# A GLA and mixture-of-experts kernel: loop branches with a marker, GpSimd's expert stage written out, the output bias moved to VectorE

## The chip, the cores and the metric

The kernel runs on one core of one Trainium2 chip. The metric is the device time of one execution in microseconds; the kernel before has a median of 1883.63 us in 3 runs (1876.54 to 1883.89).

## What is computed

Two layers over x of shape (8, 1024, 128), each behind an adaptive layer norm (mod comes from a small product of silu(c)):

```python
h = _layernorm(x) * (1 + ca) + sa
x = x + ga * attn(h)          # H = 8 heads, keys and values of 128
h = _layernorm(x) * (1 + cb) + sb
x = x + gb * ffn(h)

def step(S, qkva):            # attn: gated linear attention, q and k with l2 norm
    q_t, k_t, v_t, a_t = qkva
    S = a_t[..., None] * S + k_t[..., None] * v_t[:, :, None, :]
    o_t = jnp.einsum('bhkv,bhk->bhv', S, q_t)
    return (S, o_t)           # then o @ Wo

gate_scores = x @ Wg + bg     # ffn: top-1 of E = 8 experts, hidden width 512
top1 = jnp.argmax(gate_scores, axis=-1)
h = jax.nn.relu(jnp.einsum('btd,edh->beth', x, W1) + b1[None, :, None, :])
y = jnp.einsum('beth,ehd->betd', h, W2) + b2[None, :, None, :]
```

## The kernel before

**Stages.** After a prologue (all weights are loaded, the modulation rows are worked out) comes the chunk stage: 64 chunks of 128 tokens, each through projections, the attention in 7 levels of doubling reach (`level`, 1 to 6, with level 0 in `own`), the state update, the residual, the second norm, the gate and the place of each token in a table ordered by expert. Then a short plan is made, and the expert stage works on 72 tiles of 128 tokens, each of one expert.

**The order of the chunk stage** is written out by hand, as a list for each engine (PE_ORDER, ACT_ORDER, DVE_ORDER, POOL_ORDER, SP_ORDER); each engine runs its list once a slot, with a lag a step for the chunk it works on. `slots` (L329) writes slots -2 to 3 straight, slots 4 to 61 as a loop on each engine with two slots a turn (29 turns, 28 backward branches, counted by the register ops and branches that stand at L333), and the rest straight. On TensorE a slot begins with level 6 of the chunk before (L533) and ends with the first value projection (L467). Each loop runs on its engine by itself; the engines meet only at semaphores.

**The expert stage** has for each tile n: GpSimd gathers the tile's rows from HBM by an indirect DMA (`gather`, L902), 3 tiles ahead, into a ring of 8 buffers; TensorE transposes them (L634), multiplies by the first weights (L643) and then by the second (L654), and adds the output bias as one more product, a row of ones times the bias row (L656); ScalarE copies the expert's first weights to a fixed place and applies bias and relu (both at L711, a helper's line); VectorE copies the transposed rows (L1191), multiplies the output by gb (L1198) and adds x (L1201); GpSimd scatters the result to HBM (L918). TensorE and ScalarE read the tile's expert number from SBUF into a register (`value_load`). `tiles` (L347) writes 8 tiles straight, 64 as a loop with 8 tiles a turn, and two more steps.

In step n TensorE does the transpose of tile n, the first product of n-1 and the second of n-2. GpSimd in step n gathers tile n+3 and then scatters tile n-2. Since in the loop n is a register, GpSimd first copies the tile's column of row numbers to a buffer at a fixed address (`token_row`, L904), waits for that copy (L905), and gathers with it (L906); the scatter uses the same buffer.

The loads of the prologue count up one semaphore, `weights_in`, and all engines wait for all 21 of them.

Of the kernel before, what the change touches and what calls it, by code (L numbers as in the profile page):

```python
# [6 lines left out]
I32 = mybir.dt.int32  # L7
# [78 lines left out]
def adaln_gla_moe(nc, x, wq, wk, wv, wg, wo, gate_w, gate_b, w1, w2, b2, c, wmod,  # L86
                  ident, level_masks, diag_mask, descending, before, earlier, thresholds, region, tile_no,
                  row_numbers, spare_numbers, rows, slots_table, out):
    with ExitStack() as ctx:
# [13 lines left out]
        b2_sb = sb("b2_sb", [1, E * D])  # L103
# [21 lines left out]
        def twice(name, shape):  # L125
# [68 lines left out]
        token_row = [sb(f"token_row{n}", [P, 1], I32) for n in range(RING)]  # L194
# [4 lines left out]
        tile_h, gated = ([o_sb[:, at + n * P:at + (n + 1) * P] for n in range(2)] for at in (0, 2 * P))  # L199
# [76 lines left out]
        token_row_ready = sem("token_row_ready")  # L276
        tile_w1_ready, tile_h_ready, tile_hid_ready, gated_ready, tile_out_ready = (
            sem(f"{n}_ready") for n in ("tile_w1", "tile_h", "tile_hid", "gated", "tile_out"))
# [49 lines left out]

        def slots(engine, slot):  # L329

            for i in range(FIRST, LOOP[0]):
                slot(i, i % 2)
            with engine.Fori(LOOP[0] // 2, LOOP[1] // 2) as n:  # L333
                for par in range(2):
                    slot(n * 2 + par, par)
            for i in range(LOOP[1], LAST + 1):
                slot(i, i % 2)
# [9 lines left out]
        def tiles(engine, step):  # L347

            for n in range(RING):
                step(n, n)  # L350
            with engine.Fori(1, TILES // RING) as turn:
                for r in range(RING):
                    step(turn * RING + r, r)
            for n in (TILES, TILES + 1):
                step(n, n % RING)
# [18 lines left out]
        def _(sp):  # L374
# [5 lines left out]
                     (gate_b_sb[:, :], gate_b), (desc_sb[:, :], descending), (b2_sb[:, :], b2),  # L380
# [47 lines left out]
        def _(pe):  # L428
# [199 lines left out]
            def tile_step(n, r):  # L628
                if live(n):

                    pe.wait_ge(tile_in[r], turns(n))
                    if third(n):
                        pe.wait_ge(tile_h_ready, n - 1)
                    nc.tensor.transpose(bank_t[r % 2][:, 0:P], ring[r][:, 0:D], ident_sb[:, :]).then_inc(tile_t_done, 1)  # L634
                if live(n - 1):

                    b = (r - 1) % 2
                    pe.wait_ge(tile_w1_ready, n)
                    pe.wait_ge(tile_h_ready, n)
                    if third(n - 1):  # L640
                        pe.wait_ge(tile_hid_ready, n - 2)
                    for f in range(FC):
                        last = mm(bank_hid[b][:, f * P:(f + 1) * P], tile_w1[b][:, f * P:(f + 1) * P], tile_h[b][:, :],  # L643
                                  start=True, stop=True)
                    last.then_inc(tile_hid_done, 1)
                if live(n - 2):

                    expert = pe.value_load(expert_row[0:1, bass.ds(n - 2, 1)], min_val=0, max_val=E - 1)
                    pe.wait_ge(tile_hid_ready, n - 1)
                    if third(n - 2):  # L650
                        pe.wait_ge(gated_ready, n - 3)
                    to = bank_out[r % 2][:, 0:D]
                    for f in range(FC):
                        mm(to, hid[r % 2][:, f, :], w2_sb[:, bass.ds(expert * (FC * D) + f * D, D)],  # L654
                           start=(f == 0), stop=False)
                    mm(to, ones_sb[0:1, :], b2_sb[:, bass.ds(expert * D, D)], start=False,  # L656
                       stop=True).then_inc(tile_y_done, 1)

# [199 lines left out]
        def _(pool):  # L858
# [41 lines left out]
            def gather(n, r):  # L900

                if not isinstance(n, int) or n >= RING:  # L902
                    pool.wait_ge(tile_stored[r], turns(n - RING))
                hold(nc.gpsimd.tensor_copy(token_row[r][:, :], token_rows[:, bass.ds(n, 1)])).then_inc(token_row_ready, 1)  # L904
                pool.wait_ge(token_row_ready, n + 1)  # L905
                hold(nc.gpsimd.indirect_dma_start(ring[r][:, 0:3 * D], None, rows[:, :],  # L906
                                                  offset(token_row[r][:, 0:1]))).then_inc(tile_in[r], 16)
# [3 lines left out]
            def tile_step(n, r):  # L911
                if live(n):
                    gather(n + AHEAD, (r + AHEAD) % RING)
                if live(n - 2):

                    b = (r - 2) % RING
                    pool.wait_ge(tile_out_ready, n - 1)  # L917
                    hold(nc.gpsimd.indirect_dma_start(out[:, :, :].rearrange("b t d -> (b t) d"),  # L918
                                                      offset(token_row[b][:, 0:1]), ring[b][:, 3 * D:4 * D], None,
                                                      bounds_check=last_row, oob_is_err=False)).then_inc(tile_stored[b], 16)  # L920
# [38 lines left out]
            for n in range(AHEAD):  # L959
                gather(n, n)  # L960
            tiles(pool, tile_step)
# [6 lines left out]
        def _(dve):  # L968
# [217 lines left out]
            def tile_step(n, r):  # L1186
# [5 lines left out]
                if live(n - 2):  # L1192

                    row = ring[(r - 2) % RING]
                    dve.wait_ge(tile_y_done, n - 1)
                    if third(n - 2):
                        dve.wait_ge(tile_out_ready, n - 3)
                    v.tensor_tensor(gated[r % 2][:, :], bank_out[r % 2][:, 0:D], row[:, 2 * D:3 * D],  # L1198
# [147 lines left out]
```

## Time and profile before

| what | value |
|---|---|
| median of 3 runs | 1883.63 us (1876.54 to 1883.89) |
| the profiled execution | 1885.82 us |
| its span, first to last instruction | 1884.0 us |
| mean granted TensorE clock | 0.946 |
| TensorE (PE) busy | 1637.3 us, 87% |
| VectorE (DVE) busy | 1247.8 us, 66% |
| ScalarE (ACT) busy | 1064.1 us, 56% |
| GpSimd (POOL) busy | 794.3 us, 42% |

Busy shares are over the whole span, and the stages differ; what bounds one is read from its own stretch. Idle time of an engine is put down to the work or the transfer that ended it, or to "issue" where the profile shows nothing it waited for. Records of the sequencers (register ops, branches, waits) are not counted as busy; their engines carry a q in some views, and PEld is TensorE's weight load.

### The profile page before, as it was taken

To read this page: it belongs to the slowest core of one execution; us is meant where nothing else is said; L and a number is where in the kernel's file an instruction comes from. 1 tells how busy PE (TensorE), PEld (TensorE's weight loads), DVE (VectorE), ACT (ScalarE), POOL (GpSimd) and SP (SyncE) were. 2 spreads that over 40 slices of the span, in tenths; PEclk is the share of its full clock that TensorE was granted. 3 is DMA by queue.
4 is the path that set the end of the run, shared out by engine and by line. 5 is a ranking of instruction groups with operands and counts; after the bars stand their busy time and mean duration, and the time that the engine had idled before them with its cause. 6 is when DMAs were issued, how large, how long until landed. Compare 5 with 4: busy or idle time off the path is not lost. (4 is left out here: it accounts for less than half of the span.)

```text
span 1884.0 us, 86763 instructions
## 1 busy us (share of the span) xinstructions
PE 1637.3 (87%) x34560; PEld 1439.1 (76%) x34561; DVE 1247.8 (66%) x3660; ACT 1064.1 (56%) x2859; POOL 794.3 (42%) x747
## 2 busy tenths in 40 slices
PE   2799899889998999999999999999999998577776
PEld 2688788778877888888888888888888787466675
DVE  3488777777777777777777777777777777322222
ACT  0366566556655656666666666666666565355544
POOL 2144344444334333344443344344444444466665
PEclk8799899999999999999999999999999999699989
DMA  5000000000000000000000000000000000122222
GB/s 183 6 17 17 16 17 17 17 16 15 17 16 17 17 17 17 17 17 17 17 17 17 17 17 17 16 17 17 17 17 17 17 17 14 43 79 75 78 72 62
DMA packets 50509, 53.83 MB, mean 29 GB/s; under 512 B 10701, under 2 KB 43991, under 8 KB 49666
## 3 DMA queue, kind: packets, MB, share of 16 engines
q1 hardware_dynamic: 40994, 29.49, 5.0%
q0 software_dynamic: 9184, 19.03, 3.5%
q8 instruction: 317, 5.19, 1.2%
q14 instruction: 14, 0.11, 0.0%
HBM read 31.18 MB, written 17.83 MB: 26 GB/s over the span
## 5 line engine op out<-in xcount | busy, mean ns | idle before, releaser
L1043 DVE TENSOR_TENSOR qk<-qk,t_prod 128x1024 f32<-128x1024 f32 x384 | 473.1, 1232 | 206.0 <-PE bank_l L533 97.7
L896 POOL DMA_INDIRECT slots_table<-chunk_rows,slot_no x64 | 86.8, 1357 | 589.4 <-DVE slot_no L1159 589.4
L525 PE MATMUL bank_l<-qk 128*32 128x32 f32 x16384 | 192.7, 189 | 11.4 <-DVE qk L1043 8.9
L525 PEld LDWEIGHTS bank_l<-qk 128*32 128x32 f32 x16384 | 166.1, 110 | 47.0 <-issue 23.3
L860 POOL TENSOR_TENSOR rstd<-var_eps,minus_half 128x1 f32<-128x1 f32 x128 | 128.0, 1012 | 172.7 <-DVE var_eps L987 172.7
L881 POOL TENSOR_TENSOR o_pairs<-o_sb 128x512 f32<-128x512 f32 x64 | 115.1, 1798 | 185.0 <-ACT o_sb L711 185.0
L711 ACT ACTIVATE o_sb<-bank_h,rq_norm 128x128 f32<-128x128 f32 x256 | 73.2, 369 | 169.6 <-PE bank_h L559 169.6
L439 PE MATMUL bank_q<-h_t,wq_sb 128*128 128x128 f32 x1024 | 143.8, 284 | 0.5 <-ACT h_t L711 0.5
L711 ACT ACTIVATE scores<-bank_l 32x256 f32<-32x256 f32 (+1 forms) x256 | 95.6, 374 | 83.9 <-PE bank_l L533 81.5
L533 PEld LDWEIGHTS bank_l<-qk 128*64 128x64 f32 x1024 | 45.7, 170 | 121.4 <-issue 121.4
L439 PE MATMUL bank_a<-h_t,wg_sb 128*128 128x128 f32 x1024 | 137.9, 279 | 0.0
L439 PE MATMUL bank_k<-h_t,wk_sb 128*128 128x128 f32 x1024 | 137.7, 278 | 0.0
L711 ACT ACTIVATE o_sb<-bank_y,rq_norm 128x128 f32<-128x128 f32 x256 | 73.2, 369 | 113.6 <-PE bank_y L559 113.6
L439 PEld LDWEIGHTS bank_k<-h_t,wk_sb 128*128 128x128 f32 x1024 | 128.9, 197 | 0.0
L439 PEld LDWEIGHTS bank_q<-h_t,wq_sb 128*128 128x128 f32 x1024 | 126.1, 194 | 2.7 <-ACT h_t L711 0.8
L439 PEld LDWEIGHTS bank_a<-h_t,wg_sb 128*128 128x128 f32 x1024 | 127.2, 195 | 0.0
L860 POOL TENSOR_TENSOR rk_norm<-sumsq,minus_half 128x8 f32<-128x8 f32 x64 | 107.2, 1675 | 30.8 <-DVE sumsq L1076 28.9
L557 PE MATMUL bank_h<-state,qk 128*128 (+1 forms) x512 | 105.9, 289 | 14.5 <-issue 14.3
L711 ACT ACTIVATE qk<-bank_q 128x512 f32<-128x512 f32 x128 | 76.8, 600 | 73.0 <-PE bank_q L439 73.0
L533 PE MATMUL bank_l<-qk 128*64 128x64 f32 x1024 | 55.0, 264 | 72.5 <-issue 72.5
L557 PE MATMUL bank_y<-state,qk 128*128 (+1 forms) x512 | 105.0, 287 | 14.2 <-issue 13.9
L1068 DVE COPY_PREDICATED near<-left_masks,bank_l 128x128 f32<-128x128 int32 x320 | 111.3, 348 | 0.0
(205 smaller groups left out, 4162.8 us busy)
## 6 DMA issues: line engine op xcount, KB each, us to landing
rows<-h_x SPq DMA_DIRECT2D x64, 128.0 KB, 1.8
x_next<-x SPq DMA_DIRECT2D x64, 64.0 KB
x_res<-x SPq DMA_DIRECT2D x64, 64.0 KB, 1.8
rows<-mod_rows SPq DMA_DIRECT2D x64, 64.0 KB, 1.6
w_sb<-w SPq DMA_DIRECT2D x2, 1032.0 KB, 7.3
w_sb<-w SPq DMA_DIRECT2D x2, 1024.0 KB, 9.7
slots_table<-chunk_rows,slot_no POOLq DMA_INDIRECT x64, 3.9
alpha<-rows,token_row POOLq DMA_INDIRECT x39
```

What stands on the lines that cost most here:

```text
L439: last = mm(to[:, h * P:(h + 1) * P], head(w, g * HG + h), tokens, start=True, stop=True)
L525: last = mm(to[at, h * n:(h + 1) * n], k[:, at], moving, start=True, stop=True)
L533: last = mm(to[at:at + m, h // 2 * m:(h // 2 + 1) * m], k[:, 0:m], q[:, m:2 * m], start=True, stop=True)
L557: mm(to[:, at:at + P], head(qds[par], h), state[:, bass.ds(base + h * P, P)], start=True, stop=False)
L711: return nc.scalar.activation(out_, in_, what, **kw)
L860: return nc.gpsimd.tensor_tensor(out_, in_, minus_half[:, 0:in_.shape[1]], ALU.pow)
L881: nc.gpsimd.tensor_tensor(half, o_sb[:, 0:4 * D], o_sb[:, 4 * D:8 * D], ALU.add).then_inc(heads_step[0], 1)
L896: hold(nc.gpsimd.indirect_dma_start(slots_table[:, :].rearrange("r (p one) -> (r p) one", one=1), offset(slot_no[:, 0:1]), chunk_rows[:, 0:1],
L1043: v.tensor_tensor(both_of, both_of, side_products(par, m), ALU.mult).then_inc(queries_ready[l], 1)
L1068: hold(v.copy_predicated(to, mask, src)).then_inc(near_read[l], 1)
```

## The change

There are three parts.

[...]
2. GpSimd's part of the expert stage has no loop: all 72 steps are written out. The column of row numbers is at a fixed address in each, so the copy, its buffer and the wait for it are gone, and gather and scatter take the numbers where they are.
3. The output bias is added by VectorE, from a copy in all 128 partitions (before it lay in one), ahead of the multiply by gb; VectorE reads the expert number for it. TensorE's bias product is gone, and its wait for a free output bank now names VectorE's addition instead of its multiply.

```diff
-        b2_sb = sb("b2_sb", [1, E * D])
+        b2_sb = sb("b2_sb", [P, E * D])
...
+        def loop(engine, first, end):
+            return nc.Fori(first, end, engines=bass.OrderedEngineSet([engine.engine]), hint_back_edge=True)
...
-            with engine.Fori(LOOP[0] // 2, LOOP[1] // 2) as n:
+            with loop(engine, LOOP[0] // 2, LOOP[1] // 2) as n:
...
-            with engine.Fori(1, TILES // RING) as turn:
+            with loop(engine, 1, TILES // RING) as turn:
...
-                     (gate_b_sb[:, :], gate_b), (desc_sb[:, :], descending), (b2_sb[:, :], b2),
+                     (gate_b_sb[:, :], gate_b), (desc_sb[:, :], descending), (b2_sb[:, :], b2.broadcast_to((P, E * D))),
...
-                        pe.wait_ge(gated_ready, n - 3)
+                        pe.wait_ge(biased_ready, n - 3)
...
-                    mm(to, ones_sb[0:1, :], b2_sb[:, bass.ds(expert * D, D)], start=False,
-                       stop=True).then_inc(tile_y_done, 1)
+                    last.then_inc(tile_y_done, 1)
...
-                hold(nc.gpsimd.tensor_copy(token_row[r][:, :], token_rows[:, bass.ds(n, 1)])).then_inc(token_row_ready, 1)
-                pool.wait_ge(token_row_ready, n + 1)
                 hold(nc.gpsimd.indirect_dma_start(ring[r][:, 0:3 * D], None, rows[:, :],
-                                                  offset(token_row[r][:, 0:1]))).then_inc(tile_in[r], 16)
+                                                  offset(token_rows[:, n:n + 1]))).then_inc(tile_in[r], 16)
...
             for n in range(AHEAD):
-                gather(n, n)
-            tiles(pool, tile_step)
+                gather(n)
+            for n in range(TILES):
+                gather(n + AHEAD)
+                if n >= 2:
+                    scatter(n - 2)
+            for n in (TILES - 2, TILES - 1):
+                scatter(n)
...
+                    expert = dve.value_load(expert_row[0:1, bass.ds(n - 2, 1)], min_val=0, max_val=E - 1)
                     dve.wait_ge(tile_y_done, n - 1)
...
-                    v.tensor_tensor(gated[r % 2][:, :], bank_out[r % 2][:, 0:D], row[:, 2 * D:3 * D],
+                    v.tensor_tensor(biased[r % 2][:, :], bank_out[r % 2][:, 0:D], b2_sb[:, bass.ds(expert * D, D)],
+                                    ALU.add).then_inc(biased_ready, 1)
+                    dve.wait_ge(biased_ready, n - 1)
+                    v.tensor_tensor(gated[r % 2][:, :], biased[r % 2][:, :], row[:, 2 * D:3 * D],
                                     ALU.mult).then_inc(gated_ready, 1)
```

TensorE's instructions where the loop of the chunk stage begins, before; the unconditional branch enters the loop, and L533 is level 6:

```order
L587 MATMUL bank_m<-gate_w_sb,h_t 128x8
L467 MATMUL bank_a<-wvo_sb,h_t 128x512
L333 UNCONDITIONAL_BRANCH
L333 ISA
L533 MATMUL bank_l<-qk 64x64 x8
...
L333 REGISTER_ALU
L333 COMPARE_AND_BRANCH
```

The same place in the changed kernel, where the loop stands at L335 and level 6 at L535:

```order
L335 UNCONDITIONAL_BRANCH
L335 BRANCH_PREFETCH_HINT
L335 ISA
L535 MATMUL bank_l<-qk 64x64 x8
...
L335 REGISTER_ALU
L335 COMPARE_AND_BRANCH
```

Nothing moved but the marker, which stands between the entry and the first instruction of a turn; the other engines' loops have it at the same place.

GpSimd's instructions in the expert stage before, a scatter (L918) to a scatter, in the loop; alpha and qk are buffers of the ring:

```order
L918 DMA out<-qk1,token_row7 8192x128 [waits tile_out_ready,weights_in]
L903 ISA
L904 ISA [waits tile_stored5]
L904 COPY token_row5<-token_rows 128x1 [waits weights_in]
L905 REGISTER_ALU
L906 DMA qk0<-rows,token_row5 128x384 [waits token_row_ready,weights_in]
L917 REGISTER_ALU
L918 DMA out<-alpha0,token_row0 8192x128 [waits tile_out_ready,weights_in]
```

GpSimd's instructions at such a place in the changed kernel:

```order
L914 DMA out<-qk1,token_rows 8192x128 [waits tile_out_ready,weights_in]
L905 DMA qk0<-rows,token_rows 128x384 [waits tile_stored4,weights_in]
L914 DMA out<-qk1,token_rows 8192x128 [waits tile_out_ready,weights_in]
L905 DMA qk0<-rows,token_rows 128x384 [waits tile_stored5,weights_in]
L914 DMA out<-alpha0,token_rows 8192x128 [waits tile_out_ready,weights_in]
```

The copy, the register work and the wait for the copy are gone; gather and scatter alternate with nothing between them.

VectorE's instructions of a tile step in the expert stage, before:

```order
L1191 COPY o_sb<-bank_q 128x128 [waits tile_hid_done,tile_t_done]
L1198 TENSOR_TENSOR o_sb<-bank_y,alpha0 128x128 [waits tile_out_ready,tile_y_done]
L1201 TENSOR_TENSOR alpha0<-o_sb,alpha0 128x128 [waits gated_ready]
L1188 REGISTER_ALU
L1191 COPY o_sb<-bank_m 128x128 [waits tile_hid_done,tile_t_done]
```

And in the changed kernel:

```order
L1192 COPY o_sb<-bank_q 128x128 [waits tile_hid_done,tile_t_done]
L1196 ISA
L1196 TENSOR_LOAD expert_row
L1196 ISA x2
L1200 ISA [waits tile_out_ready,tile_y_done]
L1200 TENSOR_TENSOR o_sb<-bank_k,b2_sb 128x128
L1203 TENSOR_TENSOR o_sb<-o_sb,alpha1 128x128 [waits biased_ready]
L1206 TENSOR_TENSOR alpha1<-o_sb,alpha1 128x128 [waits gated_ready]
L1189 REGISTER_ALU
```

The read of the expert number stands between the copy of the transposed rows and the wait for TensorE's product, and the addition of the bias ahead of the multiply.

## Rows read from the trace of the kernel before

**Rows 1.** The page's costliest groups: busy, mean ns, idle time before and its releaser

```profile
L533 PE MATMUL bank_l<-qk 128*64 128x64 f32 x1024 | 55.0, 264 | 72.5 <-issue 72.5
```

**Rows 2.** Timeline of TensorE in the chunk loop: start us, us, what, idle before

```profile
835.14 1.12 PE L533 MATMUL bank_l<-qk 128*64 128x64 f32 x16 [2.36 <-issue]
...
858.31 0.69 PE L533 MATMUL bank_l<-qk 128*64 128x64 f32 x16
...
882.74 1.12 PE L533 MATMUL bank_l<-qk 128*64 128x64 f32 x16 [2.45 <-issue]
```

**Rows 3.** Branches of both loops: ns min/median/max, first and last start

```profile
L333 POOLq COMPARE_BRANCH  x29: 40/53/58, 195.5 to 1548.2; - x29
...
L333 PEldq COMPARE_BRANCH  x29: 76/3608/3863, 200.1 to 1551.6; - x29
...
L333 DVEq COMPARE_BRANCH  x29: 50/56/67, 201.3 to 1552.5; - x29
...
L351 PEldq COMPARE_BRANCH  x8: 79/218/255, 1677.4 to 1868.0; - x8
```

**Rows 4.** Windows of TensorE: stretch, us, busy (matmuls), clock, DMA share, GB/s

```profile
835.00:838.00 3.00, 2.86 (x56) 0.50 0.02 5
...
858.00:861.00 3.00, 3.00 (x114) 1.00 0.05 15
```

**Rows 5.** Windows: stretch, us, busy PE, PEld, DVE, ACT, POOL, clock, DMA

```profile
176.15:1530.95 1354.80, 1237.70 (x28953) 1088.05 (x28952) 1016.11 (x2969) 817.50 (x2186) 543.79 (x448) 0.96 0.06 17
1530.95:1574.61 43.66, 42.64 (x1036) 37.57 (x1035) 35.38 (x104) 29.20 (x80) 18.89 (x15) 1.00 0.06 17
1638.71:1874.44 235.73, 189.87 (x1327) 165.16 (x1326) 59.69 (x210) 122.77 (x348) 153.70 (x208) 0.97 0.25 75
```

**Rows 6.** Timeline of TensorE, where it waits for VectorE

```profile
191.48 0.73 PE L525 MATMUL bank_l<-qk 128*32 128x16 f32 x64 [1.80 <-DVE qk L1043]
...
388.93 0.72 PE L525 MATMUL bank_l<-qk 128*32 128x16 f32 x64 [1.04 <-DVE qk L1043]
```

**Rows 7.** Timeline of GpSimd in the expert stage

```profile
1702.43 1.02 POOL L918 DMA_INDIRECT out<-alpha,token_row  x1 [0.30 <-issue]
1703.42 0.23 POOL L904 COPY token_row<-token_rows 128x1 int32 x1
1704.45 1.01 POOL L906 DMA_INDIRECT alpha<-rows,token_row  x1 [0.81 <-POOL token_row L904]
1705.77 1.02 POOL L918 DMA_INDIRECT out<-qk,token_row  x1 [0.30 <-issue]
...
1712.86 1.00 POOL L906 DMA_INDIRECT alpha<-rows,token_row  x1 [2.44 <-issue]
...
1822.88 0.99 POOL L906 DMA_INDIRECT alpha<-rows,token_row  x1 [3.29 <-issue]
```

**Rows 8.** Timeline of one expert tile: TensorE's first and last product, VectorE's multiply

```profile
1859.65 0.33 PE L634 MATMUL bank_q<-ident_sb,qk 128*128 128x128 f32 x1 [0.80 <-DMA qk<-rows,token_row]
...
1861.80 0.48 PE L656 MATMUL bank_k<-b_sb,ones_sb 1*128 x2
...
1862.64 0.29 DVE L1198 TENSOR_TENSOR o_sb<-bank_k,alpha 128x128 f32<-128x128 f32 x1 [2.33 <-PE bank_k L656]
```

**Rows 9.** The chain that ended last, at the expert stage's head: start us, us, what

```profile
1627.74 3.01 DMA alpha<-rows,token_row
...
1636.64 0.58 PE bank_y L656 x2
...
1637.91 0.80 issue
```

**Rows 10.** ScalarE's reads of the expert number: ns min/median/max

```profile
L833 ACTq TENSOR_LOAD <-expert_row x72: 272/278/484, 1620.8 to 1864.4; - x72
```

**Rows 11.** VectorE's first work on the timeline; DMA over 0 to 25 us, 40 slices

```profile
16.52 0.37 DVE L1243 TENSOR_REDUCE own_token<-diag_sb 128x32 f32<-128x128 int32 x1 [16.52 <-DMA spare_sb<-spare_numbers]
...
GB/s 0 0 25 129 98 123 275 366 368 341 229 301 334 347 367 420 413 406 400 319 274 170 67 122 285 381 357 409 409 395 406 419 433 421 436 423 436 408 419 223
```

More of the change, by code:

```diff
@@ L193, in adaln_gla_moe @@
         token_rows = sb("token_rows", [P, TILES + AHEAD], I32)
-        token_row = [sb(f"token_row{n}", [P, 1], I32) for n in range(RING)]
         ring = [buf[:, at:at + 4 * D] for buf in (*alphas, *qks) for at in (0, 4 * D)]
         tile_w1 = [buf[:, 0:EXPERT_W] for buf in kds]
-        tile_h, gated = ([o_sb[:, at + n * P:at + (n + 1) * P] for n in range(2)] for at in (0, 2 * P))
+        tile_h, gated, biased = ([o_sb[:, at + n * P:at + (n + 1) * P] for n in range(2)] for at in (0, 2 * P, 4 * P))
         hid = [q_sq[:, n * F:(n + 1) * F].rearrange("p (f t) -> p f t", f=FC) for n in range(2)]
@@ L275, in adaln_gla_moe @@
         token_rows_ready = sem("token_rows_ready")
-        token_row_ready = sem("token_row_ready")
-        tile_w1_ready, tile_h_ready, tile_hid_ready, gated_ready, tile_out_ready = (
-            sem(f"{n}_ready") for n in ("tile_w1", "tile_h", "tile_hid", "gated", "tile_out"))
+        tile_w1_ready, tile_h_ready, tile_hid_ready, biased_ready, gated_ready, tile_out_ready = (
+            sem(f"{n}_ready") for n in ("tile_w1", "tile_h", "tile_hid", "biased", "gated", "tile_out"))
         state_ready = sem("state_ready")
@@ L650, in tile_step @@
                     if third(n - 2):
-                        pe.wait_ge(gated_ready, n - 3)
+                        pe.wait_ge(biased_ready, n - 3)
                     to = bank_out[r % 2][:, 0:D]
                     for f in range(FC):
-                        mm(to, hid[r % 2][:, f, :], w2_sb[:, bass.ds(expert * (FC * D) + f * D, D)],
-                           start=(f == 0), stop=False)
-                    mm(to, ones_sb[0:1, :], b2_sb[:, bass.ds(expert * D, D)], start=False,
-                       stop=True).then_inc(tile_y_done, 1)
+                        last = mm(to, hid[r % 2][:, f, :], w2_sb[:, bass.ds(expert * (FC * D) + f * D, D)],
+                                  start=(f == 0), stop=(f == FC - 1))
+                    last.then_inc(tile_y_done, 1)
             pe.wait_ge(weights_in, 16 * NW)
@@ L898, in route, with gather, scatter @@
                                                   None)).then_inc(slots_stored, 16)
-            def gather(n, r):
-                if not isinstance(n, int) or n >= RING:
+            def gather(n):
+                r = n % RING
+                if n >= RING:
                     pool.wait_ge(tile_stored[r], turns(n - RING))
-                hold(nc.gpsimd.tensor_copy(token_row[r][:, :], token_rows[:, bass.ds(n, 1)])).then_inc(token_row_ready, 1)
-                pool.wait_ge(token_row_ready, n + 1)
                 hold(nc.gpsimd.indirect_dma_start(ring[r][:, 0:3 * D], None, rows[:, :],
-                                                  offset(token_row[r][:, 0:1]))).then_inc(tile_in[r], 16)
+                                                  offset(token_rows[:, n:n + 1]))).then_inc(tile_in[r], 16)
             last_row = pool.to_reg(B * T - 1)
[L911 to L920, printed above, removed]
+            def scatter(n):
+                r = n % RING
+                pool.wait_ge(tile_out_ready, n + 1)
+                hold(nc.gpsimd.indirect_dma_start(out[:, :, :].rearrange("b t d -> (b t) d"),
+                                                  offset(token_rows[:, n:n + 1]), ring[r][:, 3 * D:4 * D], None,
+                                                  bounds_check=last_row, oob_is_err=False)).then_inc(tile_stored[r], 16)
             def slot(i, turn):
```

## The prediction

> **What bounds the kernel now.** I read the page's costliest groups first, then the timeline at the places they point to, then the windows by stage.
>
> The span has two stages. From 57 us to about 1600 us runs the loop over 64 chunks, and there TensorE is the bound: between 1530.95 and 1574.61, two chunk slots with no loop branch in them, it is busy 42.64 of 43.66 us [rows 5]. From 1625 us to the end run the 72 expert tiles.
>
> In the chunk stage one thing is odd. The group of level 6 (L533), first in a slot, stands after 72.5 us of idle time whose end the profile puts down to nothing ("issue") [rows 1]. On the timeline it is one gap of 2.36 us before the group at 835.14, none at 858.31, and one of 2.45 us at 882.74: every second slot, where the loop that holds two slots jumps back [rows 2]. The branch itself shows why. After the gap the granted clock is 0.50, the lower of the two levels: 56 matmuls start in 3 us there, against 114 in the same place of a slot without a gap [rows 4].
>
> In the expert stage GpSimd is the bound. Its operations follow one another with a fixed rhythm: scatter, copy of one column of row numbers, 0.81 us idle while it waits for that copy, gather, 0.30 us idle, scatter; from 1702.43 to 1705.77 that is 3.34 us a tile [rows 7]. TensorE needs from 1859.65 to 1862.28, 2.63 us, and had waited for a gather before that; VectorE is idle 2.33 us before its multiply [rows 8].
>
> **Part 1: the marker on the chunk loop.** From the level 6 group at 176.15 to the one at 1530.95 there are 56 slots and 28 backward branches in 1354.80 us, so 48.39 us a pair [rows 5]. A pair without a branch took 43.66 us [rows 5]; the slot from 858.31 to 882.74, inside the loop, is 24.43 less its gap of 2.45, or 21.98, which makes 43.96 [rows 2]. I take 43.8: 4.59 us a pair, 128.5 us in all. Of it 72.5 us are the gaps [rows 1], some 38 us the slow clock (two slots' excess over 43.8 and the gap is 1.3 to 1.5 us in the ordinary pair), and the rest lies in a few disturbed pairs. In some of these TensorE waits 1.80 or 1.04 us for VectorE [rows 6], which the marker does not cure, so I leave 7 us and count **-121.5 us**. With the gap gone TensorE's own work is next, not another engine: VectorE is busy 35.4 of 43.66 us there, ScalarE 29.2 [rows 5].
>
> If the jump target is what the sequencer has fetched ahead, then on the last turn it is the fall-through that is missing. No row shows that; the two sides are nothing (not taken cost 0.076 us) and one whole branch of 3.6 us [rows 3]. I take the latter, with its clock, as **+3.7 us** once. The other engines' branches cost 0.06 us [rows 3] and have nothing to give; the marker is one more sequencer instruction a turn on each, of the order of that branch, on engines that wait for TensorE: nothing, and 28 x 0.06 = 1.7 us on TensorE if it isn't run ahead of.
>
> [...]
>
> **Part 2: GpSimd written out.** The copy and its wait go. The scatter after a gather stands 0.30 us behind it, since nothing but issue lies between; I expect the gather to follow the scatter likewise. A tile is then 1.00 + 0.30 + 1.02 + 0.30 = 2.62 us [rows 7]. The 0.81 us could instead belong to the gather itself; then 1.00 + 0.81 + 1.02 + 0.30 = 3.13 us, only the copy's own 0.2 gained. I take 2.62, because the idle time is put down to the copy. Two gathers waited 2.44 and 3.29 us in place of 0.81 [rows 7]; nothing tells why, so their 4.1 us stay. From the first scatter at 1638.71 to the seventieth at 1874.44 it took 235.73 us [rows 5]; now 69 x 2.62 + 4.1 = 184.9: **-50.8 us**.
>
> Does something else come due before 2.62 us? TensorE: 2.63 less the bias multiply of 0.48 is 2.15 us [rows 8], clear of it by 0.47. The ring: a gather's rows land 3.01 us after its start [rows 9], TensorE's step takes 2.15, VectorE's three operations about 0.95, the wait to the scatter 0.80 [rows 9], the scatter and a gap 1.32: 8.2 us, and four tiles have 10.5. Both have slack at full clock. At the lower clock TensorE would need 4.3 us a tile and become the bound, but the clock was at 0.97 in this stage [rows 5], and the idle times in it now get shorter. These two slacks are why I count all of the 0.72 us.
>
> The gathers at the head come 1.3 us apart, where copy and wait made it 1.0 + 0.2 + 0.8 = 2.0, and the first 0.3 us sooner without the copy; three of them carry the first scatter, so it gains 0.3 + 2 x 0.65 = 1.6 us. Its chain also loses the 0.58 us of the bias multiply [rows 9] and gains an addition of 0.33: **-1.9 us**.
>
> **Part 3: the bias.** The multiply leaves TensorE and is hidden already, as above. VectorE gains an addition of 0.29 us like the multiply [rows 8] with a wait of 0.04, and one read of the expert number, 0.28 us on ScalarE [rows 10], both in 2.3 us of idle time: nothing. TensorE's wait for a free output bank now names the addition, which comes ahead of the multiply: nothing. In the prologue the bias is read by 128 partitions, 512 KB instead of 4. All work waits for these loads until 16.52 us, while they flow at 300 to 420 GB/s [rows 11]: 0.508 MB by 0.37 is **+1.4 us**, between 0 (if another load ends last) and 1.9 (by 0.27, as in the slower slices ahead of 13 us).
>
> [...]
>
> **Sum.** 1885.8 (the profiled execution; its span is 1884.0) - 121.5 + 3.7 - 50.8 - 1.9 + 1.4 = 1716.7. That execution lies 2.2 us above the median of 1883.6, so 1714.5, say **1715 us**.
>
> **The rivals.**
> A: the marker changes nothing on TensorE. For it: no row shows a marked branch. Against: the cost is a fetch by all signs (only the longest body pays it). 1715 + 121.5 - 3.7 = 1833 us.
> B: the marker hides part: half of the gap, with the clock falling as before, leaves 28 x (1.3 + 1.4) = 76 us, or 1791; a quarter of the gap and half of the clock's price, 1753.
> C: GpSimd's tile is longer than 2.62. One VectorE operation in its way each tile, 69 x 0.29 = 20 us, gives 1735; the whole 0.81 left before the gather, 69 x 0.51 = 35 us, gives 1750.
> D, slower than before: the marker drops what was fetched in order, so each turn pays one more fetch at its head, and the branch still pays its own. With gap and clock that is 28 x 4.6 = 129 us on top of A: 1833 + 129 = 1962. It beats the expert stage's gain of 52 us from 1.9 us a turn on. Against it: the other engines' bodies need no fetch, and TensorE's goes on in order after the marker.
>
> **How the numbers follow.** Forecast 0.58, A 0.11, B 0.10, C 0.17, D 0.04. The range: down to 1695 if the exit costs nothing (-3.7), the two long waits go (-4.1), the disturbed pairs are clean (-7) and a slot is a tenth shorter than I took; up to 1765 it holds C whole and the milder half of B. Outside are A, D and the worse half of B, 0.20. Measuring this kernel can tell about 0.5% from no change, 9 us: all but D are faster by more. Faster 0.95, same 0.01, slower 0.04.
>
> **What would show it.** TensorE's branch in the chunk loop near 0.2 us, no idle time before level 6, clock 1.00 throughout and 43.8 us a pair: part 1. About 3 us of idle time on TensorE right after the last turn: the exit. Gathers and scatters 0.30 us apart, 2.62 us a tile, TensorE still waiting for gathers: part 2. VectorE's first work at 17.9 us: part 3. I am wrong if the branch still takes 3.6 us (A), if the gap before the gather stays near 0.8 or the DMAs grow (C), or if TensorE, ScalarE or VectorE no longer waits in the expert stage.

## The result and the profile after

| | time, us | ratio to the kernel before |
|---|---|---|
| before, 8 runs | 1881.09 (1876.54 to 1885.26) | |
| changed, 8 runs | 1795.39 (1791.88 to 1801.06) | 0.9547 [0.953, 0.9564] |
| forecast | 1715 (1695 to 1765) | |

The change saves 86 us, 4.5%. The forecast had 169, so the result lies 30 us above the top of its range. The profiled execution has a span of 1798.1 us. Cut where [rows 5] cut the kernel before, it shows where the difference lies. In the windows of the changed kernel the columns after the stretch are its length, busy time (and count) of PE, PEld, DVE, ACT and POOL, granted clock, DMA share and GB/s:

```profile
178.16:1435.24 1257.08, 1196.99 (x28954) 1053.72 (x28953) 1018.03 (x2969) 817.55 (x2186) 543.74 (x448) 1.00 0.06 18
1545.57:1787.17 241.60, 175.01 (x1172) 166.76 (x1170) 74.81 (x275) 119.18 (x344) 137.22 (x138) 0.84 0.25 73
```

| stretch | before | after | difference | forecast |
|---|---|---|---|---|
| start to the loop's 1st level-6 group | 176.15 | 178.16 | +2.0 | +1.4 |
| 56 slots of the loop | 1354.80 | 1257.08 | -97.7 | -121.5 |
| to the first scatter | 107.76 | 110.33 | +2.6 | +1.8 |
| to the seventieth scatter | 235.73 | 241.60 | +5.9 | -50.8 |
| to the end | 9.56 | 10.93 | +1.4 | 0 |
| span | 1884.0 | 1798.1 | -85.9 | -169.1 |

Two thirds of the miss (56.7 of 83.2 us) is the expert stage, which became no shorter at all; most of the rest (23.8) is the loop over slots.

**The loop over slots.** The marker is `hint_back_edge=True` in the diff; in the trace it is one sequencer instruction more at the head of each turn, of 36 ns on TensorE and 31 to 39 ns on the other engines (medians). TensorE's branch and marker in the changed kernel (ns min/median/max, first and last start), against 3608 ns in [rows 3]:

```profile
L335 PEldq BRANCH_PREFETCH_HINT  x29: 36/36/52, 154.9 to 1412.1; - x29
L335 PEldq COMPARE_BRANCH  x29: 87/376/407, 202.1 to 1455.9; - x29
```

The timeline of TensorE in the changed kernel (start us, us, line, operation, out<-in, count, idle before), just behind one jump and behind the last turn:

```profile
831.62 1.10 PE L469 MATMUL bank_a<-wvo_sb,h_t 128*128 128x512 f32 x2
832.65 0.69 PE L535 MATMUL bank_l<-qk 128*64 128x64 f32 x16
...
834.17 0.34 PE L500 MATMUL bank_l<-qk 128*32 128x16 f32 x21
835.07 0.56 PE L500 MATMUL bank_l<-qk 128*32 128x16 f32 x43 [0.56 <-issue]
...
1457.16 0.69 PE L535 MATMUL bank_l<-qk 128*64 128x64 f32 x16
1457.78 0.41 PE L481 MATMUL bank_m<-k_sq,selectors 128*32 128x128 f32 x3
1460.12 0.53 PE L481 MATMUL bank_m<-k_sq,selectors 128*32 128x128 f32 x11 [1.94 <-issue]
```

Against [rows 2], nothing stands idle before level 6 (L535) any more, and the granted clock is 1.00 over the whole loop. But a shorter stall has appeared behind the jump, inside the group of level 0 (L500), and the profile shows nothing that TensorE waits for there. Over the 56 slots it adds up to 15.3 us, by the costliest groups of that stretch:

```profile
L500 PE MATMUL bank_l<-qk 128*32 128x16 f32 x3584 | 46.4, 185 | 15.3 <-issue 15.3
```

At the exit the same kind of stall costs 1.94 us, and the granted clock is 0.61 from 1460.12 to 1463.00 behind it.

**The expert stage.** This is the timeline of one stall there. GpSimd (POOL) is at L905 (gather) and L914 (scatter); ScalarE's relu is q_sq at L711; L645 is the first product, L656 the second, L1200 the addition of the bias:

```profile
1649.82 1.91 PE L645 MATMUL bank_a<-o_sb,qk 128*128 128x128 f32 x8
...
1651.11 0.97 POOL L905 DMA_INDIRECT qk<-rows,token_rows  x1 [0.30 <-DVE qk L1206]
...
1651.53 1.25 PE L656 MATMUL bank_y<-w_sb,q_sq 128*128 x8
1652.38 1.02 POOL L914 DMA_INDIRECT out<-qk,token_rows  x1 [0.30 <-issue]
...
1652.72 1.06 PE L645 MATMUL bank_h<-o_sb,qk 128*128 128x128 f32 x8
1653.70 0.97 POOL L905 DMA_INDIRECT qk<-rows,token_rows  x1 [0.30 <-issue]
1655.76 1.14 ACT L711 ACTIVATE q_sq<-bank_a,qk 128x128 f32<-128x128 f32 x4 [5.42 <-remote]
1655.91 0.29 DVE L1200 TENSOR_TENSOR o_sb<-bank_y,b_sb 128x128 f32<-128x128 f32 x1 [4.68 <-remote]
...
1657.04 1.15 PE L656 MATMUL bank_k<-w_sb,q_sq 128*128 x8 [3.26 <-ACT q_sq L711]
...
1657.67 1.01 POOL L914 DMA_INDIRECT out<-alpha,token_rows  x1 [3.01 <-DVE alpha L1206]
```

GpSimd does what was forecast: gather and scatter 0.30 us apart. But the product of 1649.82 ends, by the profile, at 1651.73, and ScalarE, which had waited for nothing else since 1650.34, starts on its result at 1655.76, 4.0 us later. The next product ends at 1652.78; VectorE starts on it at 1655.91, 3.1 us later. Two results that ended 1.05 us apart reach their readers 0.15 us apart, and 1.1 us after GpSimd's last DMA instruction (1654.67). The profile knows no releaser for these ("remote": it matched no instruction that ended then). TensorE itself had not stopped: it went on to the products of 1652.72. So its signals came late and in a bunch. Before, VectorE began 0.36 us after the end of the last product [rows 8]. Then all resumes: the next scatter follows 2.60 us later, the one after it 4.95 us later. The stalls come back every second or third tile. The waits of the stage (us in total, times, longest):

```profile
DVE o_sb L1200 <- remote: 77.9, 18, 5.8
ACT q_sq L711 <- remote: 51.6, 11, 6.8
...
POOL out L914 <- DVE alpha L1206: 36.7, 12, 4.0
```

The profile models TensorE's ends, so the delay stands in no row of TensorE's, but in those of its readers: 5.42 us before ScalarE's relu of 1655.76 and 4.68 us before VectorE's addition of 1655.91.

The trace also records when semaphores changed, and there the delay stands by itself. The signals for the products that end at 1651.73, 1652.78 and 1653.78 were recorded at 1655.69, 1655.78 and 1655.91. Over the stage 97 of TensorE's 195 recorded signals came more than 0.5 us after the modelled end of the last product for them, at most 5.1 us; in the kernel before it was 1 of 200. ScalarE's and VectorE's came 0.01 us after the end of their instructions in both kernels. A small form of the delay is in the kernel before as well: 54 of the 200 came over 0.1 us late, and 53 of these 0.37 to 0.55 us after the end of an indirect DMA, within the 1.00 us between scatter and gather (1703.45 to 1704.45 in [rows 7]).

A register read that takes longer would delay a reader too, but ScalarE's reads of the expert number are as long as in [rows 10]:

```profile
L833 ACTq TENSOR_LOAD <-expert_row x72: 274/278/495, 1529.9 to 1780.0; - x72
```

### The profile page after: what moved, and what is told of

Read it like the earlier page. It is cut to its first block and busy times, and to the rows that moved or that the text cites. A ratio compares the mean times of both kernels' runs of the same rounds, so it can differ in the third digit from the quotient of the medians.

```text
span 1798.1 us, 86678 instructions
## 1 busy us (share of the span) xinstructions
PE 1584.4 (88%) x34416; PEld 1408.2 (78%) x34417; DVE 1266.7 (70%) x3733; ACT 1061.9 (59%) x2859; POOL 776.6 (43%) x672
## 5 line engine op out<-in xcount | busy, mean ns | idle before, releaser
L711 ACT ACTIVATE o_sb<-bank_h,rq_norm 128x128 f32<-128x128 f32 x256 | 73.2, 369 | 170.4 <-PE bank_h L561 170.4
L711 ACT ACTIVATE o_sb<-bank_y,rq_norm 128x128 f32<-128x128 f32 x256 | 73.2, 369 | 114.7 <-PE bank_y L561 114.7
L711 ACT ACTIVATE qk<-bank_q 128x512 f32<-128x512 f32 x128 | 76.8, 600 | 76.0 <-PE bank_q L441 76.0
L559 PE MATMUL bank_y<-state,qk 128*128 (+1 forms) x512 | 105.0, 287 | 15.3 <-issue 15.0
L711 ACT ACTIVATE qk<-bank_k 128x512 f32<-128x512 f32 x128 | 76.5, 597 | 59.1 <-PE bank_k L441 59.1
L711 ACT ACTIVATE scores<-near 32x256 f32<-32x256 f32 x256 | 105.0, 410 | 2.2
L860 POOL TENSOR_TENSOR rq_norm<-sumsq,minus_half 128x8 f32<-128x8 f32 x64 | 104.9, 1640 | 0.0
```

The lines of the kernel that those rows point to most:

```text
L559: mm(to[:, at:at + P], head(qds[par], h), state[:, bass.ds(base + h * P, P)], start=True, stop=False)
L711: return nc.scalar.activation(out_, in_, what, **kw)
L860: return nc.gpsimd.tensor_tensor(out_, in_, minus_half[:, 0:in_.shape[1]], ALU.pow)
```

## The experiments

Stage times are from the first to the seventieth scatter, each from its window. Each run was timed beside the kernel before on its own chip, so ratios are compared. Theories on the expert stage: **P**, the late signals come with the faster tiles; **B**, with the bias on VectorE; **M**, with the marker in the loops over tiles. Later P was split into **H** (GpSimd's dense row of indirect DMAs holds TensorE's signals up) and **R** (something behind GpSimd can't take a tile in under 3.35 us).

| run | edit to | us | ratio | stage, us |
|---|---|---|---|---|
| e1 marker only | before | 1792.58 | 0.9498 [0.9462, 0.9533] | 235.55 |
| e2 GpSimd written out only | before | 1890.33 | 1.001 [0.9979, 1.0041] | 237.81 |
| e3 bias on TensorE | changed | 1795.19 | 0.952 [0.9472, 0.9569] | 233.86 |
| e4 no marker over tiles | changed | 1801.70 | 0.9556 [0.952, 0.9592] | 238.75 |
| e5 small write, one a tile | changed | 1796.06 | 0.9567 [0.9535, 0.9599] | 240.79 |
| e6 small write, two a tile | changed | 1796.71 | 0.9572 [0.9541, 0.9604] | 240.14 |
| e7 scatter twice | changed | 1893.33 | 1.0075 [1.0048, 1.0102] | 337.87 |
| e8 scatter by SyncE | changed | 1706.67 | 0.9077 [0.9043, 0.911] | |
| e9 write and wait, each tile | changed | 1782.94 | 0.9418 [0.938, 0.9455] | 223.73 |
| e10 the same, every second | changed | 1794.41 | 0.9472 [0.9433, 0.9511] | 239.50 |
| e11 marker on TensorE alone | changed | 1798.20 | 0.9494 [0.9456, 0.9532] | 242.56 |
| e12 long write, no wait | changed | 1768.04 | 0.9368 [0.9342, 0.9394] | 214.07 |
| e13 TensorE: 4 slots a turn | changed | 1824.21 | 0.9639 [0.9597, 0.9682] | 240.98 |
| e14 e9 and e13 | changed | 1799.82 | 0.9542 [0.9501, 0.9584] | 224.06 |
| e15 half as long a write | changed | 1808.34 | 0.9491 [0.9452, 0.953] | 243.59 |
| e16 two such writes | changed | 1806.43 | 0.9477 [0.9432, 0.9522] | 237.42 |

### Which part does it

**e1**, the marker alone:

```diff
-            with engine.Fori(LOOP[0] // 2, LOOP[1] // 2) as n:
+            with loop(engine, LOOP[0] // 2, LOOP[1] // 2) as n:
...
-            with engine.Fori(1, TILES // RING) as turn:
+            with loop(engine, 1, TILES // RING) as turn:
```

> The kernel before with the marker in both loops and nothing else. In the changed kernel the chunk stage became about 91 us shorter and the expert stage (first to last scatter) went from 235.7 to 241.6 us, where 184.9 had been forecast; TensorE's semaphore updates for the tiles arrive in bursts there, up to some 5 us after the modelled end of the products, which they never do in the kernel before. Theory P (pace): the late updates come with the faster tiles, whatever made them faster. Theory B (bias): they come with the bias on VectorE, by the product that TensorE no longer makes or by VectorE's register read. Theory M: they come from the marker in the loops over tiles. By P and B this run has the whole gain of the chunk stage and an unchanged expert stage, 1881 - 91 = 1790 us. By M the expert stage takes some 57 us more than before: about 1847.

0.9498, as fast as the whole change: the marker brings all of the gain, and by itself does no harm in the expert stage (235.55 us, and no signal of TensorE's over 0.5 us late).

**e2**, GpSimd's expert stage written out alone (part 2 of the change as shown ahead):

```diff
-            tiles(pool, tile_step)
+            for n in range(TILES):
+                gather(n + AHEAD)
+                if n >= 2:
+                    scatter(n - 2)
```

> The kernel before with GpSimd's expert stage written out and nothing else: no marker, the bias on TensorE. P: tiles want to come at 2.62 us, TensorE's updates come late, and the stage stays at about 236 to 242 us: 1881 us, within 5. B and M: tiles at 2.62 us, the stage about 185 us, 1881 - 51 = 1830 us.

1.001: worth nothing, although the copy and its wait are gone. It has no marker and no bias on VectorE, and the same late signals (80 of 191 by over 0.5 us); from its waits over the expert stage:

```profile
DVE o_sb L1196 <- remote: 67.3, 15, 5.6
```

So B and M are both out, P stands. **e3** puts the bias back on TensorE in the changed kernel, and VectorE's addition and read go:

```diff
+                    mm(to, ones_sb[0:1, :], b2_sb[:, bass.ds(expert * D, D)], start=False,
+                       stop=True).then_inc(tile_y_done, 1)
```

> The changed kernel with the bias back on TensorE (marker and written-out GpSimd remain). B: expert stage 185 us, 1795 - 57 = 1738 us, faster than both kernels. P and M: the expert stage stays at about 240 us, 1795 us.

**e4** takes the marker from the loops over tiles:

```diff
-            with loop(engine, 1, TILES // RING) as turn:
+            with engine.Fori(1, TILES // RING) as turn:
```

> The changed kernel without the marker in the loops over tiles (it stays in the loops over slots). M: 1795 - 57 = 1738 us. P and B: 1795 us, plus at most 7 jumps of TensorE at some 0.2 us.

0.952 and 0.9556: neither helps, as P says. Part 3 shows no effect on the time: e3's interval holds the changed kernel's ratio. The stage of its profiled execution is 7.7 us shorter, and no run tells why.

### GpSimd's row of DMAs, or the pace of a tile

**e5** and **e6** were to open pauses by a small write between the DMAs:

```diff
+                nc.gpsimd.memset(breath[:, n:n + 1], 0.0)
                 gather(n + AHEAD)
```

> The changed kernel with one small GpSimd write (128x1, to a buffer nobody reads) between the gather and the scatter of each tile. Theory H (held): TensorE's semaphore updates do not get out while GpSimd issues indirect DMAs with only 0.30 us between them, and come about 1 us after GpSimd has stopped; so GpSimd and TensorE wait for each other in turn. Theory R (rate): something behind GpSimd, TensorE at its granted clock or the transfers, takes tiles at no less than about 3.35 us on average. H: the pause is some 0.5 to 0.6 us once a tile, and if that is enough for the updates a tile takes about 2.9 us: stage 206 instead of 242, 1760 us. If it is not enough by H, 1795. R: 1795.

> The same with such a write before the gather and before the scatter. GpSimd then needs some 3.1 to 3.2 us a tile. H: no late updates, stage about 223 instead of 242 us, 1776 us. R: 1795.

0.9567 and 0.9572, no change. But they don't speak for R: the write of 0.12 to 0.15 us lay inside the 0.30 us that stand between two indirect DMAs anyway, and tiles still came at 2.6 us between the stalls. There was no pause. **e7** goes the other way. GpSimd gets a third DMA a tile, so it is slower than in the kernel before, but has no pause either:

```diff
+                hold(nc.gpsimd.indirect_dma_start(scratch[:, :],
+                                                  offset(token_rows[:, n:n + 1]), ring[r][:, 3 * D:4 * D], None,
+                                                  bounds_check=last_row, oob_is_err=False)).then_inc(tile_stored[r], 16)
```

> The changed kernel with a second scatter of each tile, to a scratch tensor, right behind the first: three indirect DMAs a tile, 0.30 us apart, 3.9 us a tile for GpSimd, slower than the 3.34 us of the kernel before, at which no update was late. The output is the reference's. R: tiles come at 3.9 us with no late updates: stage 282, 1835 us. H: the updates are late all the same and the tiles take well over 3.9 us on average, some 4.6: stage 330, 1880 us.

The stage takes 337.9 us, 4.90 us a tile, where GpSimd alone needs 3.9 and TensorE would keep up even at half clock (17 products a tile at 0.21 us, as the eight from 1649.82 to 1651.53 above, make 3.6). Its windows, waits and timeline:

```profile
1546.05:1883.92 337.87, 206.19 (x1174) 191.43 (x1173) 74.98 (x276) 122.15 (x346) 205.96 (x208) 0.73 0.22 65
```

```profile
ACT q_sq L711 <- remote: 129.7, 31, 6.5
DVE o_sb L1203 <- remote: 99.4, 12, 8.4
```

```profile
1717.76 0.99 POOL L905 DMA_INDIRECT alpha<-rows,token_rows  x1 [0.30 <-issue]
...
1720.35 0.29 DVE L1203 TENSOR_TENSOR o_sb<-bank_y,b_sb 128x128 f32<-128x128 f32 x1 [8.43 <-PE bank_k L656]
...
1722.10 1.01 POOL L914 DMA_INDIRECT out<-qk,token_rows  x1 [3.35 <-DVE qk L1209]
```

GpSimd stops at 1718.75 because it waits for a tile; five signals of TensorE's come 1.5 to 1.7 us later (1720.21 to 1720.47). R as a pace of tiles is refuted, since tiles of 3.9 us are slower than the 3.34 that ran without a stall before. A limit on the pace of the DMAs would still fit: the stage takes 1.63 us for each indirect DMA in e7 and 1.71 in the kernel before. e12 below excludes that, as the same DMAs pass there at 1.55 us each, and at 1.75 in the changed kernel. **e8** takes the scatter from GpSimd; SyncE writes each tile with a plain DMA:

```diff
+                sp.wait_ge(tile_out_ready, n + 1)
+                sp.dma_start(out[:, :, :].rearrange("b t d -> (b t) d")[at:at + P, :],
+                             ring[r][:, 3 * D:4 * D]).then_inc(tile_stored[r], 16)
```

> The changed kernel with the scatter left out of GpSimd; SyncE writes each tile with a plain DMA to consecutive rows instead (so the rows of the output stand in another order: the step that puts them back is left out). GpSimd has one indirect DMA a tile. H: no late updates; the tile is TensorE's, 2.0 to 2.2 us: stage about 155 us, 1795 - 87 = 1710 us. R: 1795.

1706.67 us. The run leaves out the step that puts the rows of the output in their order, so its output is not the reference's. With half as many indirect DMAs a tile takes 1.90 us in the median, TensorE's own time for it, and 2.2 on average; where gathers still follow one another closely some signals are late (31 of 177 by over 0.5 us). The timeline shows tiles 1.90 us apart, and VectorE on a product 0.14 us after its end:

```profile
1650.18 1.06 PE L663 MATMUL bank_y<-w_sb,q_sq 128*128 x8
1651.07 0.95 POOL L912 DMA_INDIRECT qk<-rows,token_rows  x1 [1.25 <-DMA out<-qk]
1651.38 0.29 DVE L1203 TENSOR_TENSOR o_sb<-bank_y,b_sb 128x128 f32<-128x128 f32 x1 [0.75 <-PE bank_y L663]
1652.07 1.06 PE L663 MATMUL bank_k<-w_sb,q_sq 128*128 x8
1653.10 0.94 POOL L912 DMA_INDIRECT qk<-rows,token_rows  x1 [1.09 <-issue]
```

### How long a pause

**e9** makes GpSimd wait for its small write, as the kernel before waited for its copy; **e10** does so at every second tile (`if n % 2 == 0:` ahead of both lines).

```diff
+                nc.gpsimd.memset(breath[:, n:n + 1], 0.0).then_inc(breathed, 1)
+                pool.wait_ge(breathed, n + 1)
                 gather(n + AHEAD)
```

> In the two runs with GpSimd writes that nobody waits for, the write lay inside the 0.30 us between two indirect DMAs and made no pause, so they did not try the pause. Here GpSimd also waits for its write, ahead of each gather, as the kernel before waited for its copy: that makes a real pause, some 0.5 us more, and a tile of about 3.1 to 3.2 us. H (TensorE's updates need such pauses): no late updates, stage 220 to 225 instead of 242 us, 1776 us. R (no tile under 3.35 us on average): 1795.

> The same pause ahead of every second gather only: GpSimd at some 2.9 us a tile on average. H, if four indirect DMAs in a row are few enough for the updates: stage about 205 us, 1759 us. If they are not: late updates come back, 1795. R: 1795.

e9's tiles come 3.18 us apart nearly throughout, and no wait of its expert stage is "remote". Its signals that come over 0.1 us late, 64 of 189, come 0.50 to 0.63 us after the end of an indirect DMA, all but one. e9 is 1.3% faster than the changed kernel. GpSimd spends more time a tile than in the changed kernel, and the stage is 18 us shorter:

```profile
1547.32:1771.05 223.73, 156.64 (x1180) 140.55 (x1178) 76.83 (x281) 121.87 (x346) 145.03 (x207) 0.99 0.27 79
```

e10, with four DMAs between two pauses, is nearly where the changed kernel is (stage 239.5). Does the length of the pause do it, or GpSimd's wait on its own semaphore? **e12** has a longer write and no such wait (only one for the write of a tile before, long done):

```diff
+                if n >= 2:
+                    pool.wait_ge(breathed, n - 1)
+                nc.gpsimd.memset(breath[n % 2][:, :], 0.0).then_inc(breathed, 1)
                 gather(n + AHEAD)
```

> The changed kernel with a write of 128x512 by GpSimd ahead of each gather, which GpSimd doesn't wait for (only for the one a tile earlier, long done). It should take some 0.5 us and so make a gap of 0.6 to 0.7 us between scatter and gather, a tile of about 2.95 us. H-length (a long enough pause lets TensorE's updates out): few late updates, stage 205 to 215 instead of 242 us, 1765 us. H-wait (it takes GpSimd's wait on its own semaphore): late updates as before, 1795 us.

1768.04 us, the shortest of all kernels here that compute the reference: 6.3% under the kernel before, 1.9% under the changed one. Its windows and GpSimd's rows:

```profile
1543.16:1757.23 214.07, 157.74 (x1173) 140.18 (x1172) 74.88 (x275) 120.73 (x346) 175.41 (x208) 0.99 0.28 82
```

```profile
1654.62 1.02 POOL L916 DMA_INDIRECT out<-qk,token_rows  x1 [0.30 <-DVE qk L1211]
...
1655.60 0.58 POOL L962 MEMSET breath<- 128x512 f32 x1
...
1656.34 0.97 POOL L907 DMA_INDIRECT alpha<-rows,token_rows  x1 [0.16 <-issue]
```

From the scatter's end to the gather's start it is 0.70 us here (1655.64 to 1656.34) and 0.89 in e9. So it takes the time without a DMA, and not GpSimd's wait. Tiles come at 3.0 us, with one of 3.4 to 3.5 about every sixth. Many signals are still late (111 of 194 by over 0.5 us, at most 3.5), but they come out in time for GpSimd to wait seldom: its scatters wait 11.0 us for VectorE in the stage, against 62.8 us in the changed kernel. **e15** halves the write to 128x256 (0.37 us), **e16** has such a write ahead of the scatter as well.

> The changed kernel with a write of 128x256 (some 0.3 us) ahead of each gather, half of the last one's and not waited for. GpSimd alone would take some 2.75 us a tile. H: this pause is too short, updates late in bursts again, stage above 214 us, between 225 and 240: 1785 us. If the stage follows GpSimd's own time instead: 198 us, 1752 us.

> Such a write ahead of the gather and ahead of the scatter: GpSimd alone some 2.9 to 3.0 us a tile as with the one write of 128x512, but with two pauses of half the length. H with a least length of the pause: worse than the one long pause, about 1785 us. H by the share of time in which GpSimd issues DMAs: as the one long pause, 1768 us.

Both fall back to the stage of the changed kernel (243.6 and 237.4). GpSimd in e15:

```profile
1655.43 0.98 POOL L907 DMA_INDIRECT alpha<-rows,token_rows  x1 [0.16 <-issue]
1656.71 1.02 POOL L916 DMA_INDIRECT out<-qk,token_rows  x1 [0.30 <-issue]
1657.70 0.36 POOL L962 MEMSET breath<- 128x256 f32 x1
1658.22 0.98 POOL L907 DMA_INDIRECT alpha<-rows,token_rows  x1 [0.17 <-issue]
...
1664.66 1.01 POOL L916 DMA_INDIRECT out<-qk,token_rows  x1 [2.67 <-DVE qk L1211]
```

With 0.49 us between the DMAs once a tile the stalls are back, and twice a tile too, though GpSimd is then as slow as in e12. One pause of 0.7 us does what two of 0.5 don't. That fits the delays above: with two DMAs in a row the late signals come 0.37 to 0.63 us after the second one ends (kernel before, e9), and a pause of 0.49 us is over by then for most of them.

### The marker

**e11** leaves the marker on TensorE's loops alone:

```diff
-            return nc.Fori(first, end, engines=bass.OrderedEngineSet([engine.engine]), hint_back_edge=True)
+            return nc.Fori(first, end, engines=bass.OrderedEngineSet([engine.engine]),
+                           hint_back_edge=engine.engine == nc.tensor.engine)
```

> The changed kernel with the marker on TensorE's two loops alone; the loops of the other four engines are plain. If TensorE's jump was the whole price of the loops, as the prediction had it, 1795 us and the chunk stage as in the changed kernel (44.9 us a pair of slots). [...]

0.9494, the 56 slots in 1260.6 us against 1257.1: the markers on the four other engines do nothing that shows. **e13** asks whose the stall at L500 is:

```diff
-            with loop(engine, LOOP[0] // 2, LOOP[1] // 2) as n:
-                for par in range(2):
-                    slot(n * 2 + par, par)
-            for i in range(LOOP[1], LAST + 1):
+            per = 4 if engine.engine == nc.tensor.engine else 2
+            turns_end = LOOP[1] // per
+            with loop(engine, LOOP[0] // per, turns_end) as n:
+                for k in range(per):
+                    slot(n * per + k, k % 2)
+            for i in range(turns_end * per, LAST + 1):
```

> The changed kernel with four slots a turn in TensorE's loop over slots (14 turns for slots 4 to 59, 60 and 61 straight), the other engines unchanged. If the 0.5 to 0.8 us stall in the first products of level 0 (L500) belongs to the jump, it stands in every fourth slot: a pair goes from 44.9 to some 44.4 us on average, 14 jumps less at 0.8 us, 1795 - 11 = 1784 us. If it belongs to the slot: 1795.

1824.21 us, slower by 1% than the changed kernel. TensorE's branch and the timeline behind a jump:

```profile
L337 PEldq BRANCH_PREFETCH_HINT  x14: 31/36/52, 152.3 to 1353.3; - x14
L337 PEldq COMPARE_BRANCH  x14: 88/3078/3843, 245.2 to 1440.4; - x14
```

```profile
989.10 0.69 PE L537 MATMUL bank_l<-qk 128*64 128x64 f32 x16 [1.39 <-issue]
...
992.06 0.56 PE L502 MATMUL bank_l<-qk 128*32 128x16 f32 x43 [1.10 <-issue]
```

Neither expectation held. In a body of four slots the marker stands at the head as before, but the branch takes 3.1 us again, near the 3.6 us without a marker; no run shows why the longer body undoes the gain. The stall at level 0 stays behind the jump and is larger (1.10 us above, 0.56 in the changed kernel's row); slots without a jump ahead show none. So it goes with the jump, though the forecast saving could not be had this way. **e14** adds e9's pause:

> The changed kernel with the write that GpSimd waits for ahead of each gather (that run: 1783 us) and with four slots a turn on TensorE. They lie in different stages, so they should add up: 1783 - 11 = 1772 us if the stall belongs to the jump, 1783 if not.

0.9542 against 0.9418 for e9 alone, so e13's loss is there in full: the two stages add up, with the sign of e13 wrong.

## Why the prediction was wrong

- **What bounds the kernel, and rival A.** Right. The gap before level 6 and the low clock were TensorE's branch. The one ahead of the group at 835.14 in [rows 2] starts at 831.49 and takes 3.39 us; the products before it (L467) run until 832.78, so its first 1.29 us lie beside work and a gap of 2.36 us shows. That the cost is a fetch, as the prediction has it against rival A, the DMA records bear out. In each of the 28 taken branches of the kernel before one transfer of 16 KB starts on a queue of instructions, 0.93 to 1.54 us after the branch does, and the branch ends 1.33 to 1.52 us after that transfer; the one not taken has none inside, and the other engines' branches take 0.04 to 0.07 us. The marker takes the branch from 3608 to 376 ns, with no such transfer begun inside it, and e1 shows that it carries the whole gain. Nothing shows how the marker does it.
- **The term of -121.5 us** was mis-sized: -97.7. The step that failed in it is "with the gap gone TensorE's own work is next": a shorter stall behind the jump, 15.3 us in all, was next. Undisturbed pairs take 44.6 us rather than 43.8 (21.9 and 22.7), which makes 22 us of the 24 in 28 pairs. Rival B, "hides part", is the form that came true, at less than its mildest price of 38 us.
- **The exit.** +3.7 us forecast; loop end to first scatter grew by 2.6 where the sum had 1.8. By parts it is +4.2 to the first gather (1530.95 to 1625.76 before, 1435.24 to 1534.30 after) and -1.7 from there on, for which -1.9 had been forecast. Right in size.
- **Part 2, -50.8 us**, is the step that failed. Its mechanics were right: the gather follows at 0.30 us and an undisturbed tile takes 2.60. What failed is "does something else come due before 2.62 us?", with slack reckoned for TensorE and the ring. Both reckonings took the time from a product's end to its reader as fixed. It is not: with GpSimd's DMAs 0.30 us apart it grows to 3 to 5 us at every second or third tile. The copy and its wait, counted as pure loss, were the pause in which TensorE's signals came through. e2 shows the sum of both effects: nothing. The tell-tale was put right ("I am wrong if ScalarE or VectorE no longer waits"), but with the wrong sign; they wait more.
- **Rival C** named a longer tile, for other reasons. The DMA instructions did not grow (0.97 and 1.02 us) and stand 0.30 us apart. So neither of its prices shows, a VectorE operation in GpSimd's way or the 0.81 us left before the gather, and e3, with one VectorE operation less a tile, is no faster.
- **The clock** of the expert stage, 0.97 before and expected to stay, fell to 0.84, and to 0.73 in e7, and came back to 0.99 in e9 and e12, where TensorE has no long stalls. It followed the stalls: e7 shows them where even the low clock would have kept up.
- **Part 3, 0 and +1.4 us.** Right: e3 gives no difference. VectorE's first work stands at 17.59 us, 1.1 us later than before [rows 11], where 1.4 had been forecast; the loop's first group stands 2.0 us later.

What stays open: by what way GpSimd's indirect DMAs delay TensorE's signals and not VectorE's and ScalarE's. The runs show when it happens and what pause ends it, not the path.

## What to carry to other kernels

Idle time that an engine spends waiting for itself may be what another engine's signals get through in, as TensorE's did here in the 1.00 us between scatter and gather: before such a wait is counted as a gain, look at what becomes late once the engine issues without a pause, and try it alone. Where indirect DMAs follow one another closely and readers of TensorE's results wait on something the profile calls remote, try one pause a turn (0.70 us did it here, 0.49 us did not); the trace's records of semaphore changes show whether signals are late. A marker on a back edge was worth it here for a loop whose branch took 3.6 us, on the engine that sets the pace, with two slots in the body (0.38 us) and not with four (3.1 us); measure the branch after every change of its length.

## What had not been expected of the hardware

- TensorE's results reach their readers up to 5.1 us after their modelled end in the changed kernel, in bunches, while GpSimd issues indirect DMAs 0.30 us apart, and then in the median 1.0 us after its last DMA instruction ends in the changed kernel, 1.5 in e7. With two DMAs and then a pause of 0.89 or 1.00 us it is 0.4 to 0.6 us. A pause of 0.70 us a tile removes most of the stalls, one of 0.49 none, two of 0.49 hardly any.
- More work on GpSimd made the kernel faster: 0.58 us of useless writing a tile took 1.9% from the changed kernel's time.
- The marker cuts TensorE's jump from 3.6 to 0.38 us with two slots in the body and leaves 3.1 us with four. Behind a marked jump a stall of 0.55 us remains (15.3 us in 28 jumps).
